# Sinkhorn in two halves of four images in turn, in a layer of linear attention and routed experts

## The chip, the cores and the metric

The kernel runs on one core of a Trainium2 chip. Its time is the device time of one execution, in microseconds (us). The kernel before took 1184.27 us, the median of 3 runs (1183.75 to 1186.71). Engines are named as the profile names them: PE is TensorE (PEld its weight loads), DVE is VectorE, ACT is ScalarE, POOL is GpSimd, SP is SyncE, the queue of the plain DMAs.

## The reference

There are 8 images of 4096 tokens of 512 features. First comes a layer norm and a linear attention with head size 64, added to the input; then a layer norm, a gate over 8 experts, a Sinkhorn normalisation of the gates, the choice of the top tokens of each expert, the product of each chosen token with its expert, and a sum. The part that the change touches:

```python
def _sinkhorn(logits, num_iters=8, eps=1e-6):
    t = jnp.log(jnp.clip(logits, eps, None))
    for _ in range(num_iters):
        t = t - jax.nn.logsumexp(t, axis=-2, keepdims=True)   # over the 4096 tokens
        t = t - jax.nn.logsumexp(t, axis=-1, keepdims=True)   # over the 8 experts
    return jnp.exp(t)

gate_logits = jnp.einsum('bhnd,hde->bhne', xh, gate_w)
gates = _sinkhorn(gate_logits)
gate_values, routed_idx = jax.lax.top_k(jnp.swapaxes(gates, -2, -1), m)   # m = 4096 / 8
```

The images don't mix: each has its own sums over tokens and over experts.

## The kernel before, in words

The kernel is written engine by engine. Each engine's instructions run in the order of the program, and waits on semaphores order them between engines; there is no planner. Loops over Sinkhorn's rounds are unrolled.

**Main stage** (to about 592 us). Pairs of token tiles pass through the layer norm, the products, the attention and the sum with the input. The queue order on VectorE is written out by hand. Each of its instructions there is preceded by a wait for ScalarE or TensorE where it needs one. L775 and L777 are the one place where one VectorE instruction needs the one just before it: `dve.wait_ge` stands between them.

**Sinkhorn** (about 604 to 706 us). Tokens lie on 128 partitions, 32 tokens each; 8 images times 32 tokens times 8 experts make 2048 elements a partition. The logarithms aren't taken: the gates are kept as the clipped logits times a row factor and a column factor. `gates` (G) holds the clipped logits in the order image, token, expert, and `qT` (G2, `work_b`) the same in the order image, expert, token. `work_a` (A) takes each product. A round of VectorE has six instructions:

- L870: A = G2 times the reciprocal row sums (not in the first round);
- L834, by `sums`: `part`, the sums of A over a partition's 32 tokens, 64 numbers (8 images times 8 experts);
- TensorE, L1291: `part` times a matrix of ones, the sum over the 128 partitions, into `bank[0]`;
- L875: `inv`, its reciprocal, which waits for the semaphore s_sum;
- L876: A = G times `inv`;
- L877: `row`, the sums over the 8 experts, 256 numbers; L878: their reciprocal `row_r`.

After eight rounds L879 makes the gates. Five of the six are in a chain, and the helper at L315 is what chains them: an instruction increments the semaphore s_dve, and a wait and a nop stand before the next:

```python
def __call__(self, ins, rounds=0):
    self.n += 1
    ins.then_inc(self.sem, 1)
    self.eng.wait_ge(self.sem, rounds + self.n)
    self.eng.nop(nofuse=True)
```

In the same stretch SyncE loads the eight experts, ScalarE makes their high parts (L596) and copies their low parts (L601), and TensorE makes the differences (L1286, L1287) in `expert_rest(r)`, which stands on its queue behind the product of round r. ScalarE has its copies of all eight experts in front of its wait for the gates (s_gates).

**After it** come the copies and transposes of the gates, a binary search for each expert's threshold in 30 steps (about 712 to 778 us), the places and tables of the chosen tokens, and from about 865 us the row stage: chosen tokens are gathered, normalised, multiplied with their expert and scattered.

Of the kernel before, what the change touches and what calls it, by code (L numbers as in the profile page):

```python
# [3 lines left out]
def linear_attention_moe_kernel(nc, x, wq, wk, wv, wo, gate_w, experts, out):  # L4
# [16 lines left out]
    ALU, ACT, AX = mybir.AluOpType, mybir.ActivationFunctionType, mybir.AxisListType  # L21

    P = 128
    B, N, E = x.shape
    D = wq.shape[0]
    X = experts.shape[0]
    CH = E // P
    TB = N // P
    K = B * TB
# [6 lines left out]
    LN_EPS, CLIP_EPS, ITERS = 1e-5, 1e-6, 8  # L36
# [3 lines left out]
    SY, SW, SQ, SGATE, SLOG, SX = 64.0, 256.0, 64.0, 16.0, 1.0 / 16, 16.0  # L40
# [11 lines left out]
    ROUNDS, SB = ITERS, 4  # L52
# [6 lines left out]
    with ctx:  # L59
        def sb(name, shape, dt):  # L60
            return ctx.enter_context(nc.sbuf_tensor(name, shape, dt))

        def pb(name, shape, dt):
            return ctx.enter_context(nc.psum_tensor(name, shape, dt))

        def sem(name):
            return ctx.enter_context(nc.semaphore(name))
# [49 lines left out]
        bank = [pb(f"bank{i}", [P, 512], F32) for i in range(2)]  # L117
# [16 lines left out]
        BX, KX = B * X, K * X  # L134
# [9 lines left out]
        row, row_r = y0_w[:, 0:K], y0_w[:, K:2 * K]  # L144
# [5 lines left out]
        part = sb("part", [P, BX], F32)  # L150
        inv = sb("inv", [P, BX], F32)
# [26 lines left out]
        ones1 = sb("ones1", [P, P], F32)  # L178
# [5 lines left out]
        start = sb("start", [P, X], F32)  # L184
# [74 lines left out]
        s_const2 = sem("constants2_made")  # L259
        s_sd = sem("deviations_done")  # L260
        s_part = sem("parts_of_sum_done")
        s_sum = sem("sum_done")
        s_gates = sem("gates_done")
        s_go = sem("gates_ordered")
# [52 lines left out]
        def by_tile(a):  # L317
            return a.rearrange("p (b t j) -> p b t j", b=B, j=X)

        def to_tiles(a):  # L320
            return a.rearrange("p (b j) -> p b j", b=B).unsqueeze(2).to_broadcast([P, B, TB, X])
# [404 lines left out]
        def _(dve):  # L726
# [92 lines left out]
            chain = Chain(dve, s_dve)  # L819
            V = nc.vector  # L820
            A, Bw, Cw = work_a[:, :], work_b, work_c
            G = gates[:, :]

            def tiles(a):
                return a.rearrange("p (k j) -> p k j", j=X)

            def rows_(a):
                return a.unsqueeze(2).to_broadcast([P, K, X])

            def by_expert(a):  # L830
                return a.rearrange("p (b j t) -> p b j t", b=B, j=X)

            def sums(a):
                return V.tensor_reduce(part[:, :].rearrange("p (b j) -> p b j", b=B), by_expert(a), AX.X, ALU.add)  # L834

            G2 = Bw

            total = bank[0][:, 0:BX]
# [14 lines left out]
            for i in range(2):  # L853
                a_i = A.rearrange("p (s i j) -> p s i j", i=2, j=X)[:, :, i]
                f = i * (NA2 + 2 * X)
# [5 lines left out]
            chain(V.tensor_tensor(tiles(A), tiles(A), rows_(r1[:, :]), ALU.mult))  # L861
            chain(V.tensor_scalar(by_expert(G2), A.rearrange("p (b t j) -> p b j t", b=B, j=X), 1.0 / SGATE, CLIP_EPS,
                                  ALU.mult, ALU.max))
            sums(G2).then_inc(s_part, 1)
            V.tensor_scalar(G, A, 1.0 / SGATE, CLIP_EPS, ALU.mult, ALU.max)


            for r in range(ROUNDS):
                if r > 0:
                    chain(V.tensor_tensor(by_expert(A), by_expert(G2),  # L870
                                          row_r[:, :].rearrange("p (b t) -> p b t", b=B).unsqueeze(2).to_broadcast([P, B, X, TB]),
                                          ALU.mult))
                    sums(A).then_inc(s_part, 1)
                dve.wait_ge(s_sum, r + 1)
                chain(V.reciprocal(inv[:, :], total))  # L875
                chain(V.tensor_tensor(by_tile(A), by_tile(G), to_tiles(inv[:, :]), ALU.mult))  # L876
                chain(V.tensor_reduce(row[:, :], tiles(A), AX.X, ALU.add))  # L877
                chain(V.reciprocal(row_r[:, :], row[:, :]))  # L878
            chain(V.tensor_tensor(tiles(G), tiles(A), rows_(row_r[:, :]), ALU.mult))  # L879
            V.engine_nop().then_inc(s_gates, 1)  # L880

# [70 lines left out]
            def starts(scan):  # L952

                ends = rows2(scan)[:, :, TB - 1]
                V.tensor_copy(prev[:, 1:BX], ends[:, 0:BX - 1])
                chain(V.memset(prev[:, 0:1], 0.0))
                chain(V.tensor_tensor(part[:, :], ends, prev[:, :], ALU.subtract))
                V.engine_nop().then_inc(s_part, 1)
# [12 lines left out]
            starts(prefix)  # L971
            V.tensor_single_scalar(above, sign, 0.0, ALU.is_lt)
            chain(V.scalar_tensor_tensor(lim[:, :], prev[:, :], 1.0, need[:, :], ALU.add, ALU.add))
            dve.wait_ge(s_sum, ROUNDS + 1)
            chain(V.tensor_tensor(lim[:, :], lim[:, :], total, ALU.subtract))
            chain(V.tensor_tensor(rows2(low), rows2(prefix), of_row(lim[:, :]), ALU.is_lt))
            chain(V.tensor_tensor(low, low, equal, ALU.mult))
# [20 lines left out]

            chain(V.tensor_tensor_scan(prefix, one1[:, :].to_broadcast([P, KX]), active, 0.0, ALU.mult, ALU.add))
            starts(prefix)  # L1000
            dve.wait_ge(s_sum, ROUNDS + 2)
            counts = bank[0][:, BX:2 * BX].rearrange("p (b j) -> p j b", b=B)

            def xb(a):
# [119 lines left out]
            with dve.Fori(0, TILES // (AHEAD * RB)) as block_of_rounds:  # L1124
                with dve.If(block_of_rounds * (2 * RB) < nq):
                    with dve.Fori(0, RB) as r_in_block:
                        r = block_of_rounds * RB + r_in_block
# [20 lines left out]
        def _(pe):  # L1148
# [19 lines left out]
            for c in range(CH):  # L1168
                nc.tensor.matmul(bank[4][:, 0:X], wod[:, c].rearrange("p r d -> p (r d)"), gwc[:, c],
                                 start=c == 0, stop=c == CH - 1)  # L1170
            for c in range(CH):
                ins = nc.tensor.matmul(bank[4][:, X:NA2], wod[:, c].rearrange("p r d -> p (r d)"), inv_e[:, 0:1],
                                       start=c == 0, stop=c == CH - 1)
# [104 lines left out]
            def expert_rest(j):  # L1278

                pe.wait_ge(s_eh, j + 1)  # L1280
                pe.wait_ge(s_ex[j % 4], 16 * (j // 4 + 1))
                for c in range(CH):
                    if j * CH + c >= 2:
                        pe.wait_ge(s_el, j * CH + c - 1)
                    p_ex = bank[6 + c % 2][:, :]
                    nc.tensor.matmul(p_ex, ident[:, :], e_f[:, j % 4, c], start=True, stop=False)  # L1286
                    nc.tensor.matmul(p_ex, nid16[:, :], e_hi[:, j, c], start=False, stop=True).then_inc(s_ep, 1)  # L1287

            for r in range(ROUNDS):
                pe.wait_ge(s_part, r + 1)  # L1290
                nc.tensor.matmul(bank[0][:, 0:BX], ones1[:, :], part[:, :], start=True, stop=True).then_inc(s_sum, 1)  # L1291
                expert_rest(r)

            for t in range(HT):
                q, c = t // (HT // 4), t % (HT // 4)
# [43 lines left out]
            signs_to_tokens(3)  # L1339
            pe.wait_ge(s_cnt, BITS + 3)  # L1340
            nc.tensor.transpose(bank[5][:, 0:BX], spread[0:BX, :], ident[0:BX, 0:BX]).then_inc(s_tot, 1)
            pe.wait_ge(s_part, ROUNDS + 1)
            nc.tensor.matmul(bank[0][:, 0:BX], before[:, :], part[:, :], start=True, stop=True).then_inc(s_sum, 1)
            pe.wait_ge(s_part, ROUNDS + 2)
            nc.tensor.matmul(bank[0][:, 0:BX], before[:, :], part[:, :], start=True, stop=True)
            nc.tensor.matmul(bank[0][:, BX:2 * BX], ones1[:, :], part[:, :], start=True, stop=True).then_inc(s_sum, 1)
            pe.wait_ge(s_cmp, 1)
# [15 lines left out]
            for b in range(B):  # L1363
# [5 lines left out]
                for h in range(2):  # L1369
                    pe.wait_ge(s_oh, b * 2 + h + 1)  # L1370
                    for t in range(HT):
                        ins = nc.tensor.matmul(bank[1 + 5 * (b % 2)][0:WX, 0:P], oh_w[:, h, :, t], oh_l[:, h, t],
                                               start=h == 0 and t == 0, stop=h == 1 and t == HT - 1)
# [18 lines left out]
            with pe.Fori(0, TILES // (AHEAD * RB)) as block_of_rounds:  # L1392
                with pe.If(block_of_rounds * (2 * RB) < nq):
                    with pe.Fori(0, RB) as r_in_block:
                        r = block_of_rounds * RB + r_in_block
                        for h in range(2):
                            with pe.If(r * 2 + h < nq):
                                for i in range(4):
                                    n = r * AHEAD + h * 4 + i
                                    j = pe.value_load(et_i[0:1, bass.ts(n, 1)], min_val=0, max_val=X - 1)  # L1400
# [6 lines left out]
                                    for c in range(CH):  # L1407
                                        f = slice(c * P, (c + 1) * P)
# [3 lines left out]
                                                               stop=c == CH - 1)  # L1412
# [29 lines left out]
```

## Time and profile before

| | |
|---|---|
| median of 3 runs | 1184.27 us (1183.75 to 1186.71) |
| the profiled execution | 1185.36 us, its span 1183.6 us |
| busy in the span: VectorE | 1020.7 us (86%) |
| TensorE | 969.5 us (82%) |
| ScalarE | 728.3 us (62%) |
| GpSimd | 583.0 us (49%) |
| chain that ended last | VectorE 52%, TensorE 25% |

The profile comes from one execution, and all durations of instructions are from it. Its span lies between the first and the last instruction of the trace. The record of an instruction may end after the next one on the same engine has started, so the distance from start to start is what adds up; a duration alone is not.

### The profile page before, as it was taken

The numbers are of one execution on the slowest core, as the hardware profiler recorded it, in microseconds if no ns is written. First come the engines' busy times: TensorE is split into PE (matmuls) and PEld (weight loads), VectorE is DVE, ScalarE is ACT, GpSimd is POOL, SyncE is SP. The second block draws the span as 40 slices with busy tenths as digits, with TensorE's granted clock in tenths as the row PEclk, the third lists the DMA queues.
The fourth block names the chain that finished last, engine by engine and source line by source line (L and its number), as shares of the span: only waits on it lengthen the run. The fifth ranks groups of instructions, "written<-read, shape, count | busy, mean of one in ns | idle before, by whom it ended". The sixth has DMA issues, their size and how long they took to land.

```text
span 1183.6 us, 25902 instructions
## 1 busy us (share of the span) xinstructions
PE 969.5 (82%) x7764; PEld 709.7 (60%) x7765; DVE 1020.7 (86%) x2151; ACT 728.3 (62%) x1832; POOL 583.0 (49%) x1073
## 2 busy tenths in 40 slices
PE   7999999999999999999726452220869999999994
PEld 6988888888888888888212221110735555555552
DVE  5999999999999999999799987787957777777773
ACT  3557777777777777777933325531936555565552
POOL 7876666566666666664000003000036666666664
PEclk9999999999999999999967775555879999999998
DMA  5547767677776777775752100000035545555541
GB/s 180 149 141 239 248 227 250 232 249 233 247 249 226 248 229 251 238 240 190 311 194 71 35 0 1 0 0 0 1 91 168 170 164 170 164 165 169 172 147 45
DMA packets 59322, 192.43 MB, mean 163 GB/s; under 512 B 10462, under 2 KB 10462, under 8 KB 59232
## 3 DMA queue, kind: packets, MB, share of 16 engines
q1 hardware_dynamic: 42912, 143.30, 36.1%
q0 software_dynamic: 16320, 47.98, 12.5%
q8 instruction: 51, 0.84, 0.3%
q14 instruction: 39, 0.32, 0.1%
HBM read 103.43 MB, written 93.32 MB: 166 GB/s over the span
## 4 chain that ended last, share of the span: by engine, by line
DVE 52%; PE 25%; issue 12%; POOL 6%; ACT 3%; DMA 1%; POOLq 1%; DVEq 0%; SPq 0%; ACTq 0%
DVE y_pair L758 10%; DVE stats L748 10%; DVE big L769 10%; DVE qkv L762 4%; POOL big L475 3%; PE bank L1387 2%; PE q_banks L1409 2%; PE q_banks L1410 2%; PE q_banks L1411 2%; PE bank L1411 2%; PE bank L1410 2%; PE bank L1409 2%; PE bank L1182 2%; DVE mvx L753 2%; DVE work_a L876 2%
## 5 line engine op out<-in xcount | busy, mean ns | idle before, releaser
L1196 PE MATMUL q_banks<-w_hi,y_pair 128*128 128x200 f16 x1024 | 258.3, 252 | 4.6 <-DVE g_lo L782 4.0
L1197 PE MATMUL q_banks<-w_lo,y_pair 128*128 128x200 f16 x1024 | 257.5, 252 | 0.0
L1198 PE MATMUL q_banks<-w_hi,y_pair 128*128 128x200 f16 x1024 | 257.5, 251 | 0.0
L538 ACT ACTIVATE squares<-big,mvx 128x512 f16<-128x512 f32 x256 | 186.3, 729 | 65.8 <-DVE big L769 65.8
L400 POOL TENSOR_SCALAR y<-big,nm,rs 128x512 f32<-128x512 f32 x256 | 194.7, 768 | 14.0
L531 ACT ACTIVATE y_pair<-bank 128x512 f16<-128x512 f32 x256 | 152.8, 597 | 65.0 <-PE bank L1182 65.0
L475 POOL DMA_INDIRECT big<-out_dram,idx_g x104 | 106.6, 1025 | 174.7 <-ACT idx_g L670 141.7
L758 DVE TENSOR_TENSOR y_pair<-bank,y_pair 128x512 f16<-128x512 f32 x256 | 174.7, 682 | 10.5 <-ACT y_pair L531 10.3
L748 DVE BATCH_NORM_STATS2 stats<-big 128x6 f32<-128x512 f32 x256 | 174.8, 684 | 0.0
L1182 PE MATMUL bank<-ident,y 128*128 128x128 f32 x1024 | 155.1, 274 | 1.6 <-POOL y L400 1.3
L1182 PEld LDWEIGHTS bank<-ident,y 128*128 128x128 f32 x1024 | 126.1, 141 | 47.0 <-POOL y L400 3.2
L466 POOL DMA_INDIRECT out_dram<-big,idx_s x100 | 102.1, 1021 | 72.3 <-issue 71.4
L676 ACT ACTIVATE y_pair<-bank 128x512 f16<-128x512 f32 x98 | 58.5, 597 | 112.8 <-PE bank L1387 112.8
L1196 PEld LDWEIGHTS q_banks<-w_hi,y_pair 128*128 128x128 f16 x1024 | 100.3, 98 | 19.7 <-DVE y_pair L758 13.0
L1197 PEld LDWEIGHTS q_banks<-w_lo,y_pair 128*128 128x128 f16 x1024 | 100.6, 98 | 0.6
L1198 PEld LDWEIGHTS q_banks<-w_hi,y_pair 128*128 128x128 f16 x1024 | 100.6, 98 | 0.1
L393 POOL TENSOR_SCALAR vpx<-mvx 128x2 f32<-128x2 f32 x128 | 24.5, 191 | 150.5 <-DVE mvx L753 149.5
L395 POOL TENSOR_TENSOR rs<-vpx,mhalf 128x2 f32<-128x2 f32 x128 | 90.6, 707 | 10.6
L769 DVE SCALAR_TENSOR_TENSOR big<-bank,big 128x512 f32<-128x512 f32 x128 | 86.6, 676 | 7.4 <-PE bank L1220 7.4
L769 DVE SCALAR_TENSOR_TENSOR big<-q_banks,big 128x512 f32<-128x512 f32 x128 | 85.0, 664 | 3.5 <-PE q_banks L1220 2.7
L687 ACT ACTIVATE y<-big,nmr,rstd 128x512 f32<-128x512 f32 x99 | 79.5, 803 | 0.0
L1097 DVE BATCH_NORM_STATS2 stats<-big 128x6 f32<-128x512 f32 x100 | 68.5, 685 | 8.2 <-issue 4.9
(273 smaller groups left out, 2386.0 us busy)
## 6 DMA issues: line engine op xcount, KB each, us to landing
big<-in_L_attn_x_dram SPq DMA_DIRECT2D x128, 512.0 KB, 4.4
out_dram<-big SPq DMA_DIRECT2D x128, 512.0 KB, 2.9
big<-in_L_ffn_experts_dram SPq DMA_DIRECT2D x8, 1024.0 KB, 5.4
big<-out_dram,idx_g POOLq DMA_INDIRECT x104, 3.4
out_dram<-big,idx_s POOLq DMA_INDIRECT x100, 2.8
big<-in_L_attn_wo_dram SPq DMA_DIRECT2D x2, 128.0 KB, 2.7
big<-in_L_attn_wq_dram SPq DMA_DIRECT2D x1, 128.0 KB, 2.5
big<-in_L_attn_wk_dram SPq DMA_DIRECT2D x1, 128.0 KB, 2.8
```

What stands on the lines that cost most here:

```text
L400: nc.gpsimd.tensor_scalar(y0[:, k % 4], xr[:, q % RING, i], m[:, i:i + 1], r[:, i:i + 1], ALU.add, ALU.mult).then_inc(s_y, 1)
L466: pool.indirect_dma_start(rows, bass.IndirectOffsetOnAxis(ap=idx_s[:, i:i + 1], axis=0), yo[:, i], None, bounds_check=B * N - 1, oob_is_er ...
L475: pool.indirect_dma_start(xg[:, j], None, rows, bass.IndirectOffsetOnAxis(ap=idx_g[:, j:j + 1], axis=0), bounds_check=B * N - 1, oob_is_er ...
L531: nc.scalar.activation(y_hi[:, k % 4], p_xT[i][:, :], ACT.Copy).then_inc(s_hi, 1)
L538: nc.scalar.activation(squares[:, k % 4], xr[:, m % RING, i], ACT.Square, bias=mvx[:, k, 0:1], scale=-1.0, accum_out=ssq1[:, k:k + 1]).the ...
L748: nc.vector.bn_stats(stats[:, q % 2, i], xr[:, q % RING, i]).then_inc(s_bn, 1)
L758: nc.vector.tensor_tensor(y_lo[:, k % 4], p_xT[i][:, :], y_hi[:, k % 4], ALU.subtract).then_inc(s_lo, 1)
L769: nc.vector.scalar_tensor_tensor(xr[:, m % RING, i], p_out[i][:, :], 1.0 / SQ, xr[:, m % RING, i], ALU.mult, ALU.add).then_inc(s_x1, 1)
L1182: ins = nc.tensor.transpose(p_xT[i][:, c * P:(c + 1) * P], y0[:, k % 4, c * P:(c + 1) * P], ident[:, :])
L1196: nc.tensor.matmul(o, y_hi[:, k % 4, f], w_hi[:, c, w], start=c == 0, stop=False)
L1197: nc.tensor.matmul(o, y_hi[:, k % 4, f], w_lo[:, c, w], start=False, stop=False)
L1198: ins = nc.tensor.matmul(o, y_lo[:, k % 4, f], w_hi[:, c, w], start=False, stop=c == CH - 1)
```

## The change

Images 0 to 3 and images 4 to 7 become two halves. Each of the six instructions of a round is issued once for either half, the first half first. The order on VectorE is: the reciprocal of the sums and the multiplication by it, for one half and then for the other; then the row sums of both; the row reciprocals of both; the multiplications by the rows of both; the expert sums of both. TensorE has one product for each half, into `bank[0]` and `bank[1]`. The chain with its nop goes from these instructions: each increments a semaphore of its half (`s_sink[h]`), and the next of that half waits for its value, without a nop. There is a new wait for L865 ahead of the loop. The later waits on s_part and s_sum count on from twice the rounds.

```diff
-            sums(G2).then_inc(s_part, 1)
-            V.tensor_scalar(G, A, 1.0 / SGATE, CLIP_EPS, ALU.mult, ALU.max)
-
+            HB = B // 2
+            halves = [(slice(h * KX // 2, (h + 1) * KX // 2), slice(h * K // 2, (h + 1) * K // 2),
+                       slice(h * BX // 2, (h + 1) * BX // 2)) for h in range(2)]
+
+            def expert_sums(a, h):
+
+                e, _, c = halves[h]
+                V.tensor_reduce(part[:, c].rearrange("p (b j) -> p b j", b=HB),
+                                a[:, e].rearrange("p (b j t) -> p b j t", b=HB, j=X), AX.X, ALU.add).then_inc(s_part, 1)
+
+            for h in range(2):
+                expert_sums(G2, h)
+            V.tensor_scalar(G, A, 1.0 / SGATE, CLIP_EPS, ALU.mult, ALU.max).then_inc(s_sink[0], 1)
+            dve.wait_ge(s_sink[0], 1)
+
+            def step(r, i, h):
+
+                return 1 - h + 5 * r + i
+
+            def reciprocal_of_sums(r, h):
+
+                c = halves[h][2]
+                dve.wait_ge(s_sum, 2 * r + h + 1)
+                V.reciprocal(inv[:, c], bank[h][:, 0:BX // 2]).then_inc(s_sink[h], 1)
+
+            def times_inverse_sums(r, h):
+
+                e, _, c = halves[h]
+                dve.wait_ge(s_sink[h], step(r, 1, h))
+                V.tensor_tensor(A[:, e].rearrange("p (b t j) -> p b t j", b=HB, j=X),
+                                G[:, e].rearrange("p (b t j) -> p b t j", b=HB, j=X),
+                                inv[:, c].rearrange("p (b j) -> p b j", b=HB).unsqueeze(2).to_broadcast([P, HB, TB, X]),
+                                ALU.mult).then_inc(s_sink[h], 1)
...
             for r in range(ROUNDS):
-                if r > 0:
-                    chain(V.tensor_tensor(by_expert(A), by_expert(G2),
-                                          row_r[:, :].rearrange("p (b t) -> p b t", b=B).unsqueeze(2).to_broadcast([P, B, X, TB]),
-                                          ALU.mult))
-                    sums(A).then_inc(s_part, 1)
-                dve.wait_ge(s_sum, r + 1)
-                chain(V.reciprocal(inv[:, :], total))
-                chain(V.tensor_tensor(by_tile(A), by_tile(G), to_tiles(inv[:, :]), ALU.mult))
-                chain(V.tensor_reduce(row[:, :], tiles(A), AX.X, ALU.add))
-                chain(V.reciprocal(row_r[:, :], row[:, :]))
+                for h in range(2):
+                    reciprocal_of_sums(r, h)
+                    times_inverse_sums(r, h)
+                for h in range(2):
+                    row_sums(r, h)
+                for h in range(2):
+                    reciprocal_of_rows(r, h)
+                if r + 1 < ROUNDS:
+                    for h in range(2):
+                        times_inverse_rows(r, h)
+                    for h in range(2):
+                        dve.wait_ge(s_sink[h], step(r, 5, h))
+                        expert_sums(A, h)
+            for h in range(2):
+                dve.wait_ge(s_sink[h], step(ROUNDS - 1, 4, h))
             chain(V.tensor_tensor(tiles(G), tiles(A), rows_(row_r[:, :]), ALU.mult))
...
             for r in range(ROUNDS):
-                pe.wait_ge(s_part, r + 1)
-                nc.tensor.matmul(bank[0][:, 0:BX], ones1[:, :], part[:, :], start=True, stop=True).then_inc(s_sum, 1)
+                for h in range(2):
+                    pe.wait_ge(s_part, 2 * r + h + 1)
+                    nc.tensor.matmul(bank[h][:, 0:BX // 2], ones1[:, :], part[:, h * BX // 2:(h + 1) * BX // 2],
+                                     start=True, stop=True).then_inc(s_sum, 1)
                 expert_rest(r)
```

The three functions left out, `row_sums`, `reciprocal_of_rows` and `times_inverse_rows`, have the form of `times_inverse_sums`: a wait for the half's step before, then L877, L878 or L870 on the half's part of each tile.

## Rows read from the trace of the kernel before

**Rows 1.** the page's chain that ended last, share of the span by engine.

```profile
DVE 52%; PE 25%; issue 12%; POOL 6%; ACT 3%; DMA 1%; POOLq 1%; DVEq 0%; SPq 0%; ACTq 0%
```

**Rows 2.** stretches: busy us of PE, PEld, DVE, ACT, POOL; then PEclk, DMA, GB/s.

```profile
604.10:704.10 100.00, 56.16 (x112) 23.82 (x112) 90.48 (x48) 29.90 (x38) 0.00 (x0) 0.76 0.14 51
...
880.00:1183.00 303.00, 288.58 (x1524) 156.21 (x1522) 219.91 (x571) 169.67 (x475) 196.42 (x192) 0.98 0.46 152
```

**Rows 3.** list of waits, 604 to 706.5: total us, times, longest us.

```profile
DVE inv L875 <- PE bank L1291: 5.5, 7, 0.8
```

**Rows 4.** VectorE in order of time: start us, duration us, line, operation, output<-input.

```profile
604.15 2.29 DVE L834 TENSOR_REDUCE part<-qT 128x64 f32<-128x2048 f32 x1
606.35 1.22 DVE L865 TENSOR_SCALAR gates<-work_a 128x2048 f32<-128x2048 f32 x1
607.48 0.55 DVE L875 RECIPROCAL inv<-bank 128x64 f32<-128x64 f32 x1
...
617.17 2.29 DVE L834 TENSOR_REDUCE part<-work_a 128x64 f32<-128x2048 f32 x1
620.24 0.56 DVE L875 RECIPROCAL inv<-bank 128x64 f32<-128x64 f32 x1 [0.78 <-PE bank L1291]
620.90 2.29 DVE L876 TENSOR_TENSOR work_a<-gates,inv 128x2048 f32<-128x2048 f32 x1
623.30 2.29 DVE L877 TENSOR_REDUCE y<-work_a 128x256 f32<-128x2048 f32 x1
625.68 1.75 DVE L878 RECIPROCAL y<-y 128x256 f32<-128x256 f32 x1
627.54 2.29 DVE L870 TENSOR_TENSOR work_a<-qT,y 128x2048 f32<-128x2048 f32 x1
...
633.01 0.56 DVE L875 RECIPROCAL inv<-bank 128x64 f32<-128x64 f32 x1 [0.78 <-PE bank L1291]
```

**Rows 5.** single lines: duration ns min/median/max, first and last start.

```profile
L856 DVE SCALAR_TENSOR_TENSOR work_a<-lg,work_a x2: 1220/1223/1226, 595.3 to 596.4; 128x1024 f32<-128x1024 f32 x2
...
L875 DVE RECIPROCAL inv<-bank x8: 551/557/557, 607.5 to 696.8; 128x64 f32<-128x64 f32 x8
...
L878 DVE RECIPROCAL y<-y x8: 1753/1753/1753, 612.9 to 702.3; 128x256 f32<-128x256 f32 x8
```

**Rows 6.** VectorE in order of time, in the main stage.

```profile
300.27 0.55 DVE L762 SCALAR_TENSOR_TENSOR qkv<-q_banks,qkv 128x384 f16<-128x384 f32 x1
300.73 0.68 DVE L758 TENSOR_TENSOR y_pair<-bank,y_pair 128x512 f16<-128x512 f32 x1
301.33 0.68 DVE L748 BATCH_NORM_STATS2 stats<-big 128x6 f32<-128x512 f32 x1
```

**Rows 7.** VectorE in order of time, last energy sum of the main stage.

```profile
562.09 0.21 DVE L775 COPY en_half<-bank 128x64 f32<-128x64 f32 x1
562.34 0.29 DVE L777 TENSOR_TENSOR en<-bank,en_half 128x128 f32<-128x128 f32 x1
```

**Rows 8.** TensorE, then ScalarE, then VectorE, in order of time, last rounds.

```profile
683.35 0.69 PE L1291 MATMUL bank<-part,ones 128*128 128x64 f32 x2 [5.53 <-DVE part L834]
...
690.65 0.38 PE L1287 MATMUL bank<-big,nid 128*128 128x512 f16 x1
696.11 0.69 PE L1291 MATMUL bank<-part,ones 128*128 128x64 f32 x2 [5.09 <-DVE part L834]
...
702.58 0.60 ACT L601 ACTIVATE big<-bank 128x512 f16<-128x512 f32 x1 [0.48 <-PE bank L1287]
...
693.77 2.29 DVE L834 TENSOR_REDUCE part<-work_a 128x64 f32<-128x2048 f32 x1
...
704.14 2.29 DVE L879 TENSOR_TENSOR gates<-work_a,y 128x2048 f32<-128x2048 f32 x1
```

More of the change, by code:

```diff
@@ L261, in linear_attention_moe_kernel @@
         s_part = sem("parts_of_sum_done")
+        s_sink = [sem(f"sinkhorn_half{h}_steps") for h in range(2)]
         s_sum = sem("sum_done")
@@ new lines, in row_sums, with reciprocal_of_rows, times_inverse_rows @@
+            def row_sums(r, h):
+                e, k, _ = halves[h]
+                dve.wait_ge(s_sink[h], step(r, 2, h))
+                V.tensor_reduce(row[:, k], A[:, e].rearrange("p (k j) -> p k j", j=X), AX.X, ALU.add).then_inc(s_sink[h], 1)
+            def reciprocal_of_rows(r, h):
+                k = halves[h][1]
+                dve.wait_ge(s_sink[h], step(r, 3, h))
+                V.reciprocal(row_r[:, k], row[:, k]).then_inc(s_sink[h], 1)
+            def times_inverse_rows(r, h):
+                e, k, _ = halves[h]
+                dve.wait_ge(s_sink[h], step(r, 4, h))
+                V.tensor_tensor(A[:, e].rearrange("p (b j t) -> p b j t", b=HB, j=X),
+                                G2[:, e].rearrange("p (b j t) -> p b j t", b=HB, j=X),
+                                row_r[:, k].rearrange("p (b t) -> p b t", b=HB).unsqueeze(2).to_broadcast([P, HB, X, TB]),
+                                ALU.mult).then_inc(s_sink[h], 1)
@@ L973, in _ @@
             chain(V.scalar_tensor_tensor(lim[:, :], prev[:, :], 1.0, need[:, :], ALU.add, ALU.add))
-            dve.wait_ge(s_sum, ROUNDS + 1)
+            dve.wait_ge(s_sum, 2 * ROUNDS + 1)
             chain(V.tensor_tensor(lim[:, :], lim[:, :], total, ALU.subtract))
@@ L1000, in _ @@
             starts(prefix)
-            dve.wait_ge(s_sum, ROUNDS + 2)
+            dve.wait_ge(s_sum, 2 * ROUNDS + 2)
             counts = bank[0][:, BX:2 * BX].rearrange("p (b j) -> p j b", b=B)
@@ L1341, in _ @@
             nc.tensor.transpose(bank[5][:, 0:BX], spread[0:BX, :], ident[0:BX, 0:BX]).then_inc(s_tot, 1)
-            pe.wait_ge(s_part, ROUNDS + 1)
+            pe.wait_ge(s_part, 2 * ROUNDS + 1)
             nc.tensor.matmul(bank[0][:, 0:BX], before[:, :], part[:, :], start=True, stop=True).then_inc(s_sum, 1)
-            pe.wait_ge(s_part, ROUNDS + 2)
+            pe.wait_ge(s_part, 2 * ROUNDS + 2)
             nc.tensor.matmul(bank[0][:, 0:BX], before[:, :], part[:, :], start=True, stop=True)
```

## The prediction

> **What bounds the kernel now.** I read the page's chain of waits first: VectorE carries the largest share of the chain that ended last [rows 1]. The table by stretches then says where it is alone. Between 604.10 and 704.10 us, the eight rounds of Sinkhorn, VectorE is busy 90.48 of 100.00 us, TensorE 56.16 us (the experts' low parts) and ScalarE 29.90 us [rows 2]; in the row stage at the end it is TensorE that is full, and nothing of the change lies there. So a microsecond off VectorE's Sinkhorn sequence is one off the run, if what comes behind is ready.
>
> The list of waits names one releaser for VectorE in this stretch: seven waits of L875 for TensorE's sum over partitions, 5.5 us in all, up to 0.8 us each [rows 3]. The rest of VectorE's idle time is in joints too short for that list. They are seen in the order of time [rows 4]: L876 starts at 620.90 and takes 2.29, so it ends at 623.19, and L877, which needs it, starts at 623.30. A joint of two chained instructions costs 0.10 us more than the instruction. L875 to L875 is one round: 633.01 - 620.24 = 12.77 us. It is made of 0.56 + 2.29 + 2.29 + 1.75 + 2.29 + 2.29 = 11.47 busy, five chained joints of 0.10, and 0.78 for TensorE's answer.
>
> **What the change does to a round.** Each of the six instructions becomes two of half the elements; between an instruction and the one that needs it lies the other half's instruction, except at L875 to L876. I need three prices.
>
> (1) A half's duration. 1024 elements: the two L856 took 1.220 and 1.226 us at 128x1024 [rows 5]. The same comes out of the 2048-element rows (2.29) less 1024 elements at the rate of one per 1.04 ns ((2.29 - 0.68) us over 2048 - 512 elements, the 0.68 from L758 [rows 6]). I take 1.22. Reciprocals: 256 elements took 1.753 and 64 took 0.557 [rows 5], 6.2 ns an element, so 128 take 0.96 and 32 take 0.36. The halving itself therefore costs: 2 x 1.22 against 2.29 is 0.15 more each, and 0.16 for either pair of reciprocals. Six pairs: 0.92 us more busy time a round.
>
> (2) A joint whose semaphore is already there. In the main stage each VectorE instruction waits for ScalarE or TensorE, and where the semaphore has come, the next starts before the record of the last one ends: 300.73 to 301.33 is 0.60 for a duration of 0.68, 300.27 to 300.73 is 0.46 for 0.55 [rows 6]. In the Sinkhorn itself L865 (606.35, 1.22 long) is followed at 607.48 by L875, which waits for TensorE: 0.09 before the end [rows 4]. And the two L856, of 1.22 each with no wait between them, started 1.1 apart [rows 5]. I take 0.083 of overlap: a half instruction every 1.14, a half row reciprocal every 0.87.
>
> (3) A joint whose semaphore comes from the instruction just before. The old chain has a separate nop behind each wait and loses 0.10. The new code has the wait alone; the trace shows that form at L775 to L777: 562.09 + 0.21 = 562.30, and the next starts at 562.34 [rows 7], 0.04 to 0.05. I take 0.045; the ends are 0.04 and 0.10.
>
> The new round: L875 and L876 in two halves, each 0.36 + 0.045 + 1.14, make 3.09. The row sums, 2 x 1.14, make 2.27, the row reciprocals 2 x 0.87 = 1.74, the multiplication by the rows 2.28, the expert sums 2.27. The sum is 11.66 us (rounded only at the end), 1.11 less than now. In it TensorE's answer gives 0.78 and the joints 1.24 (five of +0.10 go, ten of -0.083 and two of +0.045 come), and the halving takes 0.92 back.
>
> Does TensorE's answer really hide? From the end of the expert sums to L875 it takes 620.24 - 619.46 = 0.78 us [rows 4]. Behind the first half's sums runs the second half's, whose start is 0.08 before the first's end and which holds VectorE 1.14: the answer is needed 1.14 - 0.08 = 1.06 after the first half's end, and comes at 0.78 or sooner (32 columns instead of 64). The second half's answer is wanted another 1.5 us later. What is queued on TensorE: behind the pair of products comes expert_rest(r), and the next round's first product waits behind it. It ran from 683.35 to 691.03 in the longest round and TensorE then idled 5.09 [rows 8]; the first half's sums now end 11.66 - 1.14 = 10.5 after the second half's of the round before, against 7.7 of work: 2.8 us to spare. The eight extra products lie in that idle time. ScalarE takes the gates only after its last expert copy, which ended at 702.58 + 0.60 = 703.18, 7.1 after the end of the last expert sums at 693.77 + 2.29 = 696.06 [rows 8]; in the new order the gates come 7.2 + 2.3 = 9.5 after those, so ScalarE is free 2.4 us ahead.
>
> **The ends.** Before the loop: L834 in halves, L865, and a wait for L865 that was not there. 1.14 + 1.14 + 1.22 + 0.045 = 3.53 from 604.15 to the first L875, now 607.48 - 604.15 = 3.33 [rows 4]: +0.20. The last round, from L875 to L879: 3.09 + 2.27 + 0.87 + 0.96 + 0.045 = 7.23, now the time from 607.48 to the same place of round one, 0.56 + 2.29 + 2.29 + 1.75 and four joints of 0.10 = 7.30: -0.07. The later waits for s_sum only carry other numbers: nothing.
>
> **The sum.** 7 x 1.11 = 7.74, less 0.20, plus 0.07: 7.6 us off. The profiled execution took 1185.36 us (span 1183.6 and 1.8 around it), so it would be 1177.8; the median of the runs before is 1184.27, 1.1 under that execution, so the prediction is 1176.7 us. With 0.10 in place of 0.045 at the direct joints (sixteen and two more) it is 1.0 more, 1177.7.
>
> A rule speaks against this. The Trainium skill, VectorE: DVE Perf Modes, section The DRAIN you can't avoid, has each operation wait until the pipe of the one before is empty, semaphore or not, and advises to keep the number of operations low rather than that of semaphores. Put with the rows, that makes every joint as dear as a chained one, the second rival below; the 0.083 of overlap at joints with a wait already met [rows 6] does not agree with it.
>
> **The rivals.**
>
> Every new joint behaves like L775 to L777, +0.045 instead of -0.083, because each instruction now waits on a semaphore of VectorE's own. Ten joints a round gain 0.128: 12.94 us a round, 0.17 slower than now; with the ends (+0.46 and +0.57) 2.2 us slower in all, 1186.5, which a measurement can't tell from no change (0.3% is 3.6 us). For it: the trace shows no own semaphore that was met one instruction earlier. Against: the waits for ScalarE and TensorE in [rows 6], which keep the overlap, and L875 behind L865 [rows 4].
>
> Every joint costs +0.10, as in the chain now. Twelve instructions with a joint each: 13.60 us a round, +0.83; seven rounds 5.8, the ends 0.6 and 1.0: 1191.7, slower. It is decided in the ten joints that are to be hidden: from a cost of +0.03 a joint on (1.11 over ten above -0.083) the change loses. For it: all five joints of today's round. Against: those have the nop and the dependence, and the diff has neither there.
>
> TensorE's answer is not hidden, because it takes over 1.06 us (the product is cold, the queue behind expert_rest late, or the wait for the first half in fact met by the second). Then at most 0.78 a round is lost again: 7.6 - 5.5 = 2.1 us gained, 1182.1. For it: TensorE runs this stretch in part at the low clock (0.76 of full speed granted on the mean [rows 2]). Against: seven equal waits at that same clock.
>
> **How the numbers follow.** The forecast 82%, the three rivals 6%, 4% and 6%, and 2% for something that I don't see. Own range of the forecast: 1175.3 (joints of 0.09 and more, a TensorE product that matters not at all, the lowest run before 0.5 under the median) to 1179.3 (direct joints of 0.10, the scatter of runs, the highest 2.4 over the median). To take in the third rival it goes to 1182.3. Faster by over 0.3% (below 1180.7) is the forecast and half of what I don't see: 0.83; same 0.12; slower 0.05.
>
> **What would show it.** Half instructions of 1.22 us on VectorE, starting 1.14 apart; reciprocals of 0.36 and 0.96; no entry for TensorE in the list of waits before the reciprocal of the sums; from one first-half reciprocal of a round to the next 11.66 us; from the first expert sums to the multiplication that makes the gates 92.4 us instead of 99.99. If those two starts are 1.27 or 1.32 apart the first or the second rival holds; if a wait for TensorE of 0.3 to 0.8 us stands before the first half's reciprocal, the third. If the stretch is 7.6 shorter and the run is not, the time was given back in the search or the row stage, and I am wrong about these being fixed in length.

## The result

The changed kernel took 1175.61 us, the median of 4 runs (1174.21 to 1175.88), against 1184.01 before, also of 4: a ratio of 0.9922 (0.9904 to 0.9939). Repeated later it took 1174.62 us against 1184.23, a ratio of 0.9923 (0.9909 to 0.9936). 0.9923 of the kernel before is 9.1 us less; 7.6 us less was forecast. The 1175.61 us lie inside the range of 1175.3 to 1179.3, but the kernel before had a lower median beside it this time; 0.9922 of the 1184.27 us that the prediction started from is 1175.0, under the low end. Direction and mechanism held; the gain was larger than the sum gave, and the range too narrow to hold it.

**Where it went.** The stretch up to the start of the multiplication that makes the gates, and the one behind it, show it. First the profile before, then after (columns as in [rows 2], here cut at the starts of the instructions themselves):

```profile
604.15:704.14 99.99, 56.16 (x112) 23.82 (x112) 90.48 (x48) 29.90 (x38) 0.00 (x0) 0.76 0.14 51
704.14:1183.60 479.46, 347.12 (x1948) 200.65 (x1948) 359.64 (x904) 254.10 (x595) 213.90 (x206) 0.84 0.31 100
```

```profile
604.24:695.00 90.76, 57.14 (x128) 25.10 (x128) 90.08 (x95) 29.89 (x38) 0.00 (x0) 0.79 0.17 56
695.00:1174.10 479.10, 346.42 (x1948) 200.17 (x1948) 359.43 (x904) 254.35 (x595) 213.91 (x206) 0.84 0.31 100
```

Sinkhorn went from 99.99 to 90.76 us, 9.23 less. VectorE was idle there for 9.5 us and is now idle for 0.7. Its busy time, in which overlapping records count once, hardly moved (90.48 to 90.08), although it runs 95 instructions instead of 48. Nothing is given back: the stretch behind is 0.4 us shorter, and over all profiles of this study it lay between 477.9 and 479.5 us, so that is scatter. Search and row stage just start sooner.

**One round of the changed kernel,** VectorE in order of time; it corresponds to [rows 4] (L889 is the old L875, L895 L876, L904 L877, L910 L878, L916 L870, L872 L834; "x2" are both halves in one row):

```profile
630.64 0.35 DVE L889 RECIPROCAL inv<-bank 128x32 f32<-128x32 f32 x1
631.02 1.22 DVE L895 TENSOR_TENSOR work_a<-gates,inv 128x1024 f32<-128x1024 f32 x1
632.16 0.35 DVE L889 RECIPROCAL inv<-bank 128x32 f32<-128x32 f32 x1
632.55 1.22 DVE L895 TENSOR_TENSOR work_a<-gates,inv 128x1024 f32<-128x1024 f32 x1
633.69 2.34 DVE L904 TENSOR_REDUCE y<-work_a 128x128 f32<-128x1024 f32 x2
635.95 1.75 DVE L910 RECIPROCAL y<-y 128x128 f32<-128x128 f32 x2
637.62 2.29 DVE L916 TENSOR_TENSOR work_a<-qT,y 128x1024 f32<-128x1024 f32 x2
639.82 2.33 DVE L872 TENSOR_REDUCE part<-work_a 128x32 f32<-128x1024 f32 x2
642.08 0.34 DVE L889 RECIPROCAL inv<-bank 128x32 f32<-128x32 f32 x1
```

From reciprocal to reciprocal it is 642.08 - 630.64 = 11.44 us, where 12.77 were and 11.66 forecast. No wait for TensorE stands in brackets before L889: the seven waits of [rows 3] are gone. L889 to L895, twice a round, is the one direct joint (an instruction right behind the one that it needs): 0.38 from start to start for 0.35 of work. All others overlap: two L904 take 2.26 from start to start, not 2 x 1.21.

### The profile page after: what moved, and what is told of

Read it like the earlier page. It is cut to its first block, busy times and chain, and to the rows that moved or that the text cites. A ratio compares the mean times of both kernels' runs of the same rounds, so it can differ in the third digit from the quotient of the medians.

```text
span 1174.1 us, 25944 instructions
## 1 busy us (share of the span) xinstructions
PE 969.7 (83%) x7780; PEld 710.8 (61%) x7781; DVE 1020.0 (87%) x2198; ACT 728.1 (62%) x1832; POOL 583.0 (50%) x1073
## 4 chain that ended last, share of the span: by engine, by line
DVE 52%; PE 25%; issue 12%; POOL 6%; ACT 3%; DMA 1%; POOLq 1%; SPq 0%; DVEq 0%; ACTq 0%
DVE y_pair L759 10%; DVE stats L749 10%; DVE big L770 10%; DVE qkv L763 4%; POOL big L476 3%; PE bank L1447 2%; PE q_banks L1469 2%; PE q_banks L1470 2%; PE q_banks L1471 2%; PE bank L1471 2%; PE bank L1469 2%; PE bank L1470 2%; PE bank L1240 2%; DVE mvx L754 2%; DVE work_a L895 2%
```

## The experiments

Each changes one thing in the changed kernel, but for the fourth, which starts from the kernel before. "The stretch" is that from the first expert sums to the start of the multiplication that makes the gates: 99.99 us before, 90.76 after. It has been the steadier measure: of the changed kernel it was taken twice, at 90.76 and 90.78.

**The same kernel again** (no edit).

> The changed kernel once more, in five rounds beside the kernel before. The profiles show the distance from the first expert sums to the multiplication that makes the gates fall from 99.99 to 90.76 us, 9.2 us. Theory (all of the gain lies in that stretch): median 9.2 us under the kernel before. Rival (some is given back behind it, as the medians of the first runs, 8.4 us apart, would have it): 7.5 to 8.5 us, and the stretch behind the gates longer than before by the difference.

Stretch 90.78 us, median 9.6 us under the kernel before, by the ratio 9.1. The part behind the gates is not longer than before (478.4 us against 479.5), so the rival falls. All of the gain is in Sinkhorn; the 8.4 us of the first medians and the 9.6 of these lie on either side of it.

**Is TensorE's answer worth what it seemed?**

```diff
-                for h in range(2):
-                    pe.wait_ge(s_part, 2 * r + h + 1)
+                pe.wait_ge(s_part, 2 * r + 2)
+                for h in range(2):
                     nc.tensor.matmul(bank[h][:, 0:BX // 2], ...
```

> TensorE takes both halves' products only when both halves' expert sums are done; all else as changed. Theory (the second half's expert sums hide TensorE's answer, worth 0.7 to 0.8 us a round): VectorE waits 0.7 us for it in seven rounds, a round takes 12.2 instead of 11.44 us, the run is 5.2 to 5.7 us longer than the changed kernel, about 3.7 us faster than before. Rival (the gain is in the joints and the answer is worth little, because expert work holds TensorE anyway): under 2 us longer.

1180.61 us, ratio to the kernel before 0.9970 (0.9958 to 0.9982); the stretch 95.83 us, 5.07 more than changed. The waits are back. Here are two of the seven, and the list of waits with their sum:

```profile
632.14 0.36 DVE L889 RECIPROCAL inv<-bank 128x32 f32<-128x32 f32 x1 [0.73 <-PE bank L1350]
...
644.17 0.36 DVE L889 RECIPROCAL inv<-bank 128x32 f32<-128x32 f32 x1 [0.50 <-PE bank L1350]
```

```profile
DVE inv L889 <- PE bank L1350: 4.4, 7, 0.7
```

4.4 us of waiting and the lost overlap of seven joints (7 x 0.08) make 5.0. So hiding the answer is worth 5.1 us, over half of the gain. The waits are not all equal: in four of these rounds the four records of the two products took 1.06 us together at a granted clock of 0.50 (1.2 GHz) and VectorE waited 0.73, in three they took 0.63 at 1.00 (2.4 GHz) and it waited 0.50. TensorE had idled 4.6 to 5.5 us before the four and 3.9 to 4.3 before the three. In the kernel before the clock was 0.50 at all seven, and each wait 0.78. The run was 6.0 us longer than the changed kernel, 0.3 more than the highest expected; the stretch explains 5.1 of it, the rest I can't tell from scatter.

**What does a nop cost where it is hidden, and where not?** A `dve.nop(nofuse=True)` behind each of VectorE's waits on `s_sink`.

> The changed kernel with a nop behind each of VectorE's waits for its own half, as the old chain had. Theory (what lies behind a wait that is already met is dealt with while the other half's instruction runs): only the direct joints grow, 18 of them by 0.06 us, so 1.0 us longer than the changed kernel. Rival (a nop stands between any two instructions and costs at each joint): about 85 joints by 0.06 us or more, 5 us or more longer, up to 12 us if the overlap of 0.08 goes too.

1175.60 us; the stretch 91.95, 1.17 more for 18 direct joints, 0.065 each, as the theory had it. The rows show both kinds: L890 to L897 now takes 0.45 from start to start (0.38 without), and the two L907 behind their nops still 2.25.

```profile
630.73 0.35 DVE L890 RECIPROCAL inv<-bank 128x32 f32<-128x32 f32 x1
631.18 1.23 DVE L897 TENSOR_TENSOR work_a<-gates,inv 128x1024 f32<-128x1024 f32 x1
...
633.92 2.34 DVE L907 TENSOR_REDUCE y<-work_a 128x128 f32<-128x1024 f32 x2
636.17 1.75 DVE L914 RECIPROCAL y<-y 128x128 f32<-128x128 f32 x2
```

**The nops alone, without halves.** The kernel before, in the five chained joints of a round:

```diff
     def __call__(self, ins, rounds=0, nop=True):
...
-                self.eng.nop(nofuse=True)
+                if nop:
+                    self.eng.nop(nofuse=True)
```

> The kernel before, whole instructions, with the nops of Sinkhorn's chained joints taken out and the waits kept. Theory: 39 direct joints fall from 0.10 to 0.04 us, 2.1 to 2.4 us faster than before, a round 12.5 us instead of 12.77. So under a third of the change's gain is to be had without the halves. Rival (the joint's cost is the semaphore's way and the nop is free): no difference from before.

1181.17 us, ratio 0.9974 (0.9965 to 0.9983), 3.1 us faster than before; the stretch 96.93, 3.06 less. That is more than expected, for two reasons. A joint without a nop costs 0.03, not 0.04: 39 joints of 0.07 less make 2.7 us. The other 0.36 us is not the nops': TensorE answered sooner in two rounds, and the seven waits for it come to 5.1 us instead of 5.5.

```profile
DVE inv L876 <- PE bank L1292: 5.1, 7, 0.8
```

The row of L876 ends at 645.49 and L877 starts at 645.53; L877 ends at 647.82 and L878 starts at 647.85:

```profile
644.93 0.56 DVE L876 RECIPROCAL inv<-bank 128x64 f32<-128x64 f32 x1 [0.78 <-PE bank L1292]
645.53 2.29 DVE L877 TENSOR_TENSOR work_a<-gates,inv 128x2048 f32<-128x2048 f32 x1
647.85 2.29 DVE L878 TENSOR_REDUCE y<-work_a 128x256 f32<-128x2048 f32 x1
```

So 2.7 of the 9.23 us that the change brought come from lines that it dropped, not from the halves: under a third, as expected.

**Halves, but one after the other.**

```diff
             for r in range(ROUNDS):
                 for h in range(2):
                     reciprocal_of_sums(r, h)
                     times_inverse_sums(r, h)
-                for h in range(2):
                     row_sums(r, h)
-                for h in range(2):
                     reciprocal_of_rows(r, h)
...
```

> The same half instructions and the same waits, but each half goes through its whole round before the other begins; every product of TensorE is then hidden by half a round. Theory (the alternation is what makes halving cheap): ten joints a round become direct, at +0.03 to +0.04 instead of -0.08 us, and the 0.05 us that an instruction behind a reciprocal saved go too; a round takes 12.5 to 12.6 us instead of 11.44, the run is 8 to 9 us longer than the changed kernel, 0 to 1 us from the kernel before. Rival (hiding TensorE's answer is what counts, the order of the halves is not): within 1 us of the changed kernel.

1183.86 us, ratio to the kernel before 0.9990 (0.9981 to 1.0000). A round is 645.59 - 633.03 = 12.56 us, the stretch 99.11, 8.3 more than the changed kernel, as expected. L904 now follows the L895 that it needs, with 0.03 between:

```profile
633.41 1.23 DVE L895 TENSOR_TENSOR work_a<-gates,inv 128x1024 f32<-128x1024 f32 x1
634.67 1.22 DVE L904 TENSOR_REDUCE y<-work_a 128x128 f32<-128x1024 f32 x1
```

VectorE waits for TensorE nowhere in this kernel, and the nops are gone: 5.5 and 2.7 us of the kernel before. Of these 8.2 us the stretch keeps 0.9. The halving (0.92 us a round was the prediction's count) and ten direct joints a round instead of five eat the rest. Halving pays because the halves alternate.

**Is an instruction shorter behind a reciprocal?** In the changed kernel the second L910 and the first L916 of a round have shorter records than their twins, 0.89 against 0.94 and 1.16 against 1.21. Both stand behind a reciprocal with their wait met. The rival is that their own operands or tiles make them shorter. Two instructions were added to a round:

```diff
                 for h in range(2):
+                    if h == 1:
+                        V.reciprocal(excl[:, :], r1[:, 0:BX])
                     row_sums(r, h)
...
                     for h in range(2):
+                        if h == 1:
+                            V.tensor_copy(tile_f[:, :], r1[:, 0:BX])
                         dve.wait_ge(s_sink[h], step(r, 5, h))
```

> The changed kernel with two more VectorE instructions a round, both of 64 elements, independent, into tiles that nothing reads then: a reciprocal between the row sums of the two halves, and a copy between the expert sums of the two. Theory (an instruction whose wait is met starts so that its record is 0.055 us shorter behind a reciprocal than behind anything else): the row sums of the second half take 1.15 to 1.16 us instead of 1.21, the expert sums behind the copy stay at 1.20 to 1.21. Rival (the short durations of the second row reciprocal and of the first multiplication by it come from their own operands, tiles or places): both sums stay at 1.21. The run is 14 x 0.4 us for the reciprocals and about 7 x 0.1 us for the copies longer.

One execution, 1179.71 us; its rows are what counts here.

```profile
634.81 1.21 DVE L904 TENSOR_REDUCE y<-work_a 128x128 f32<-128x1024 f32 x1
635.94 0.54 DVE L927 RECIPROCAL excl<-r 128x64 f32<-128x64 f32 x1
636.40 1.16 DVE L904 TENSOR_REDUCE y<-work_a 128x128 f32<-128x1024 f32 x1
...
641.35 1.21 DVE L872 TENSOR_REDUCE part<-work_a 128x32 f32<-128x1024 f32 x1
642.48 0.18 DVE L936 COPY tile_f<-r 128x64 f32<-128x64 f32 x1
642.57 1.21 DVE L872 TENSOR_REDUCE part<-work_a 128x32 f32<-128x1024 f32 x1
```

The row sum behind the reciprocal takes 1.16, the one before it 1.21; behind a copy of the same size nothing changes. The same holds for another instruction and other tiles, so the rival falls. The stretch grew by 3.97 us; the expectation counted fourteen reciprocals where there are eight (8 x 0.46 and 7 x 0.09 make 4.3, less 8 x 0.05 for the shorter row sums 3.9).

**A better order: the second half one step behind.** If direct joints cost and places behind reciprocals pay, the order first half's step n, second half's step n - 1 should win on both.

```diff
-            for r in range(ROUNDS):
+            def sums_of_half(r, h):
+
+                dve.wait_ge(s_sink[h], step(r, 5, h))
+                expert_sums(A, h)
+
+            steps = [reciprocal_of_sums, times_inverse_sums, row_sums, reciprocal_of_rows, times_inverse_rows, sums_of_half]
+            last = 6 * ROUNDS - 2
+            for n in range(last + 1):
                 for h in range(2):
...
+                    if 0 <= n - h < last:
+                        steps[(n - h) % 6]((n - h) // 6, h)
```

> The second half runs one step behind the first: first half's step n, second half's step n-1, and so on. No instruction then follows the one that it needs, the reciprocal of the sums included; one direct joint is left at either end. Theory: the two direct joints of a round fall from +0.03 to -0.09 us, and four instead of two instructions of a round stand behind a reciprocal (0.055 us less each): a round of 11.1 to 11.2 us instead of 11.44, the run 1.6 to 2.4 us faster than the changed kernel, about 1172.5. Rival (TensorE is late: the answer must come within 1.0 us, and the first half's product has only 1 us to spare behind the expert work, 7.7 of 8.7 us): waits of 0.2 us and more before the reciprocals, no gain.

1172.11 us, the fastest of all: ratio to the kernel before 0.9889 (0.9872 to 0.9905), 2.5 us under the changed kernel's 1174.62. The two were not run side by side, and by their ratios it would be 4.0; the stretch is the better measure. It is 88.16 us, 2.6 less, a round 640.29 - 629.22 = 11.07. A part of it shows both effects: L889 to the next instruction is 0.26 or 0.27, not 0.38, and L872 and L904 behind it take 1.16. They take 1.16 behind the longer L910 (0.95) too, so the length of the reciprocal is not what counts.

```profile
629.22 0.35 DVE L889 RECIPROCAL inv<-bank 128x32 f32<-128x32 f32 x1
629.48 1.16 DVE L872 TENSOR_REDUCE part<-work_a 128x32 f32<-128x1024 f32 x1
630.56 1.21 DVE L895 TENSOR_TENSOR work_a<-gates,inv 128x1024 f32<-128x1024 f32 x1
631.69 0.35 DVE L889 RECIPROCAL inv<-bank 128x32 f32<-128x32 f32 x1
631.96 1.16 DVE L904 TENSOR_REDUCE y<-work_a 128x128 f32<-128x1024 f32 x1
```

The rival, a late TensorE, is seen nowhere: VectorE waits before none of the reciprocals of the sums. TensorE idled before the first half's product in every round, but in the tightest, shown here, only 0.98 us: the expectation's 1 us to spare was a good count. Before the second half's it idled 2.06.

```profile
672.53 0.41 PE L1347 MATMUL bank<-part,ones 128*128 128x32 f32 x2 [0.98 <-DVE part L872]
675.00 0.41 PE L1347 MATMUL bank<-part,ones 128*128 128x32 f32 x2 [2.06 <-DVE part L872]
```

## Why the prediction was right in mechanism, and where its sum was off

The step that failed is the price of a half instruction in the sum: 0.87 us for a row reciprocal and 1.14 for a multiplication by the rows. The runs showed pairs of 1.67 and 2.20 us where 1.74 and 2.28 were counted. This and smaller terms made the round 11.44 us instead of 11.66, and the range left too little room below the forecast for that.

- **The stretch that bounds the run.** Right. 9.2 us off Sinkhorn were 9.1 off the run.
- **TensorE's answer hides behind the second half's sums.** Right: no wait is left, and exposing it again cost 5.07 us in the stretch. It was counted at 0.78 a round, 5.5 in all; the experiment's waits are 0.50 to 0.73, 4.4 in all, shorter where the granted clock was 1.00. The prediction had 2.8 us to spare on TensorE behind the expert work; in the changed kernel the least was 2.33:

```profile
652.52 0.41 PE L1350 MATMUL bank<-part,ones 128*128 128x32 f32 x2 [2.33 <-DVE part L872]
```

- **A joint whose wait is met keeps its overlap (step 2).** Right, semaphores of VectorE's own included, and with a nop as well. This was the point against the first two rivals, and their distances of 1.27 and 1.32 us stand nowhere in the changed kernel (with one half after the other, where most joints are direct, it is 1.26). The rule of the Trainium skill beside the second rival (VectorE: DVE Perf Modes, The DRAIN you can't avoid) holds here only where an instruction needs the one before it. The same section says that a next operation which is not held starts earlier, which the prediction left out. The rows are in line with that: with the wait met, semaphore and nop between them, two row sums still started 1.13 us apart at 1.21 of record each.
- **A direct joint at 0.045 (step 3).** Slightly mis-sized. It is 0.03 (0.38 from start to start for a record of 0.35), and two of them a round with the reciprocal's 0.35 instead of 0.36 make 3.05 of the 3.09 counted: 0.04 us a round.
- **Row reciprocals at 0.87 each and multiplications at 1.14 each (steps 1 and 2).** This is the term that was mis-sized most. Their pairs took 1.67 and 2.20 us from the round's rows, where 1.74 and 2.28 were counted: 0.15 us a round, 1.0 in the run. Two thirds of it, 0.05 for the second reciprocal and 0.05 for the first multiplication, are the shorter record behind a reciprocal, shown by the added reciprocal. The trace before could not show it, since each of its reciprocals is followed by an instruction that needs it. The rest is that the other records came out at 0.94 and 1.21 us, where 0.96 and 1.22 were taken. The remaining 0.03 of a round's 0.22 is in the pairs of sums and in rounding.
- **The ends.** 92.4 us were forecast for the stretch, 90.76 came. Seven rounds of 0.22 are 1.5 of the 1.6.
- **The starting point.** The sum was carried from one profiled execution to the median without trouble. The range failed: it left 1.4 us under the forecast, and the stretch alone came out 1.6 us shorter than forecast. The price of an instruction behind a reciprocal with its wait met had no row of its own kind, that of a direct joint one small pair (L775 to L777), and each of them occurs about fifteen times.

What the gain is made of, by the stretch: 3.06 us less without the nops (whole instructions, 96.93), a further 1.10 from halves in turn with the answer left exposed (95.83), and 5.07 from hiding the answer (90.76). In the first two steps TensorE's answers also became shorter, by 0.4 and 0.7 us (waits of 5.5, 5.1 and 4.4), which belongs to neither nops nor halves. Counted by cause, 5.5 us of waits are gone, 2.7 of nops, and about 1.1 is left for joints that now overlap, less what the halving costs.

## What to carry to other kernels

In a serial chain on one engine, splitting the data in two and alternating the halves hides both the other engine's answer and the joints, at a small price: the two halves of the expert sums took 2.26 us from start to start, where the whole took 2.20 (606.35 - 604.15 in [rows 4]). Splitting without alternating gave almost nothing (0.9990). Look first at what stands between an instruction and the next one: here a nop behind each wait cost 0.07 us a joint, 2.7 us and over a quarter of the whole gain. And let the halves run one step apart, so that no instruction follows the one that it needs.

## What the runs showed of the hardware

- On VectorE a joint costs, from the end of one record to the start of the next: +0.10 us with wait and nop on the instruction before, +0.03 to +0.04 with the wait alone, and -0.08 to -0.09 when the wait has been met one instruction earlier, with or without a nop.
- An instruction whose wait is met has a record 0.05 us shorter behind a reciprocal (row sums 1.16 instead of 1.21 us, a row reciprocal 0.89 instead of 0.94, a multiplication 1.16 instead of 1.21; in the last round of one half after the other, L889 behind L910 0.29 instead of 0.35). Behind a copy it is not shorter, and behind a reciprocal that it waits for it is not either (1.22 to 1.23, L895 of the changed kernel). Why, no run here shows.
- TensorE's product of two halves, four records, took 1.06 us where the granted clock was 0.50 (1.2 GHz) and 0.63 where it was 1.00 (2.4 GHz); VectorE's wait for it was 0.73 and 0.50 us.
